# Node features ahead of the clamped count, on VectorE and in the load queue

### What is the reference?

```python
h = (x_flat @ W_gat).reshape(M, HEADS, NUM_EXPERTS)
a_src = (h * att_src).sum(-1)
a_dst = (h * att_dst).sum(-1)
e = jax.nn.leaky_relu(a_src[src] + a_dst[dst], negative_slope=0.2)
e_max = jax.ops.segment_max(e, dst, num_segments=M)
...
agg = jax.ops.segment_sum(msg, dst, num_segments=M)
```

### What does the change do?

VectorE computes the node features before it begins on the clamped count. The load queue issues the store of the features before it loads the keys for the count. TensorE's, ScalarE's and GpSimd's programs stay as they were, as does every instruction's work.

```diff
@@ load queue (block.sync) @@
             sp.dma_start(att[:, 0], ...).then_inc(loaded, 16)
             sp.dma_start(att[:, 1], ...).then_inc(loaded, 16)
-            clamped_count.sync(sp)
             sp.wait_ge(feat_ready, 2)
             sp.dma_start(node_dram.rearrange("(t p) f -> p t f", p=P), feat[:]).then_inc(stored, 16)
+            clamped_count.sync(sp)
             sp.wait_ge(stored, 17)
@@ VectorE (block.vector) @@
-            clamped_count.vector(dve)
             dve.wait_ge(loaded, 49)
             dve.wait_ge(t_ready, NCH + 1)
             chain(dve.tensor_copy(feat[:, :, H4:G20], t_ps[:]))
             for q in range(2):
...
             dve.tensor_copy(prod[:, 0:1], prod[:, 1:2]).then_inc(feat_ready, 1)
+            clamped_count.vector(dve)
```

### Where does the old version spend its time?

How to read it: one execution, slowest core, us unless ns; L and a number is a source line. 1 busy time by engine, 2 the same in 40 slices (tenths; PEclk the granted TensorE clock), 3 DMA queues, 4 the chain that set the end, 5 groups by cost and what they waited for, 6 DMA issues and landing times. The chain is left out here.

```text
span 2844.6 us, 38871 instructions
## 1 busy us (share of the span) xinstructions
PE 2535.8 (89%) x14508; PEld 1239.4 (44%) x14508; DVE 1882.1 (66%) x3081; ACT 1409.3 (50%) x1575; POOL 263.1 (9%) x248
## 2 busy tenths in 40 slices
PE   5885999999999999999885999797864998899998
PEld 3664222222222222222243555464542776566665
DVE  2564788888888888888636999454733665334663
ACT  1332999999999999999601111103300221223211
POOL 1211000000000000000020000022022311622000
PEclk9987999999999999999997999878976999999999
DMA  1113000000020000000102110000020000100000
GB/s 41 60 37 118 9 12 13 9 9 8 8 68 9 8 8 9 8 9 1 42 22 100 49 44 15 1 1 5 1 68 8 4 2 4 4 2 3 8 23 30
DMA packets 55106, 62.41 MB, mean 22 GB/s; under 512 B 19234, under 2 KB 45090, under 8 KB 54434
## 3 DMA queue, kind: packets, MB, share of 16 engines
q1 hardware_dynamic: 50594, 59.23, 6.3%
q0 software_dynamic: 4352, 1.06, 0.8%
HBM read 42.99 MB, written 17.27 MB: 21 GB/s over the span
## 5 line engine op out<-in xcount | busy, mean ns | idle before, releaser
L621 ACT ACTIVATE program_residual<-attention_s_ps,attention_neg_bound 128x1024 f32<-128x1024 f32 x684 | 712.9, 1117 | 37.2 <-PE attention_s_ps L539 20.6
L539 PE MATMUL attention_s_ps<-attention_q_stack,k_stacks 128*128 128x512 f16 x2048 | 521.6, 383 | 32.2 <-DMA attention_q_stack<-qk_scratch 23.8
L539 PEld LDWEIGHTS attention_s_ps<-attention_q_stack,k_stacks 128*128 128x128 f16 x2048 | 158.6, 98 | 514.9 <-ACT program_residual L621 241.7
L621 ACT ACTIVATE attention_probs<-attention_s_ps,attention_neg_bound 128x1024 f32<-128x1024 f32 x340 | 357.1, 1117 | 18.5 <-PE attention_s_ps L539 10.2
L551 PE MATMUL attention_o_ps<-program_residual,v_all 128*32 128x512 f32 x2736 | 329.0, 598 | 0.0
L645 DVE TENSOR_TENSOR attention_quad_sums<-attention_half_sums 128x1024 f32<-128x1024 f32 x256 | 313.6, 1225 | 8.8
L638 DVE TENSOR_TENSOR attention_half_sums<-program_residual 128x1024 f32<-128x1024 f32 x172 | 204.3, 1219 | 50.4 <-ACT program_residual L621 50.4
L638 DVE TENSOR_TENSOR attention_half_sums<-attention_probs,program_residual 128x1024 f32<-128x1024 f32 x172 | 204.3, 1219 | 43.7 <-ACT program_residual L621 43.7
L638 DVE TENSOR_TENSOR attention_half_sums<-program_residual,attention_probs 128x1024 f32<-128x1024 f32 x168 | 199.5, 1218 | 42.3 <-ACT attention_probs L621 42.3
L551 PE MATMUL attention_o_ps<-attention_probs,v_all 128*32 128x512 f32 x1360 | 163.5, 598 | 0.0
L2559 PE MATMUL dense_hidden_ps<-graph_normed,experts_w_sb 128*128 128x512 f32 x320 | 152.8, 602 | 10.3 <-ACT dense_hidden L2585 9.0
(11 more groups left out here) (449 smaller groups left out, 3350.7 us busy)
## 6 DMA issues: line engine op xcount, KB each, us to landing
k_stacks<-qk_scratch SPq DMA_DIRECT2D x64, 128.0 KB, 2.8
attention_q_stack<-qk_scratch SPq DMA_DIRECT2D x64, 128.0 KB, 2.8
expert_raw<-in_edges SPq DMA_DIRECT2D x16, 512.0 KB, 4.9
qkv_x_in<-in_x SPq DMA_DIRECT2D x8, 512.0 KB, 4.6
qk_scratch<-qkv_k_parts SPq DMA_DIRECT2D x32, 128.0 KB, 2.0
program_residual<-in_x SPq DMA_DIRECT2D x1, 4096.0 KB, 12.9
keys_scratch<-expert_key_chunk SPq DMA_DIRECT2D x8, 512.0 KB, 3.0
experts_w_sb<-in_ew SPq DMA_DIRECT2D x2, 2048.0 KB, 11.7
```

Source lines behind the costliest of these rows:

```text
L539: mm = nc.tensor.matmul(s_ps[:, n % AHEAD, i], kst[:, j, t * P:(t + 1) * P], qst[:, G % 2, j], start=True, stop=True)
L621: nc.scalar.activation(slot(n), s_ps[:, n % AHEAD], ACT.Exp, bias=nbias[:, h:h + 1], scale=1.0 / (QS * KS)).then_inc(exp_done, 1)
```

### What were the times without the change?

| | us |
|---|---|
| median of 3 runs | 2849.59 |
| lowest, highest | 2838.98, 2851.15 |
| the profiled execution, its time | 2846.36 |
| the profiled execution, its span | 2844.6 |
| TensorE busy in the span | 2535.8 (89%) |
| VectorE busy in the span | 1882.1 (66%) |
| ScalarE busy in the span | 1409.3 (50%) |

### What happened to the run time?

| | before | after |
|---|---|---|
| median, us | 2844.63 | 2857.44 |
| lowest, highest, us | 2833.8, 2854.72 | 2847.23, 2870.2 |
| executions | 19 | 19 |
| span of the profiled execution, us | 2844.6 | 2860.8 |

The account below looks back on a forecast made before the run. The stage's slowest program bounds it: after the change keys near 2165.5, one-hot blocks 12.4, matmuls 2.0 and tail 1.2 us end near 2181.6, against 2170.8 before. That 11 us on a 2846.4 us base gives 2857 us, range 2848 to 2867.

Parts of the forecast that it names:

- What bounds the stage: The stage ends with its slowest program: before, the features' store landing near 2170.8; after, the count's end near 2181.6.
- What the features win: Features on VectorE no longer wait for histogram matmuls (4.0 us) and a tail (1.2 us): 5 to 6 us earlier.
- The keys behind the store: The count's keys, issued behind the store in the same queue, land with or just behind it, near 2165.5.
- The one-hot blocks: The count's two blocks on VectorE, 12.4 us, run after the keys land, to 2177.9.
- The store: The store of the features lands 7.3 us after issue before the change; after it, near 2165.1.
- The histogram matmuls of the second block: TensorE's half of the matmuls after the last one-hot block: 2.0 us, or up to twice that from a rested TensorE.
- The tail: The count's last part after the histogram matmuls: 1.2 us, ending the stage at about 2181.6.
- the price if the keys overtook the store: Keys land about 1.7 us after their issue, near 2161, and the change costs 6 to 7 us.
- The base: Whole-kernel time before the change: the three runs and the profiled execution average 2846.4 us.
- The chances: For the whole kernel: faster 0.02, same 0.75, slower 0.23; a small loss, likely inside 0.5%.
- The case beyond 0.5%: Same chain with low-clock matmuls, slower handoffs, keys two us later than the store: 15 to 16 us, about 2865 us.

### Why was the prediction right, and where it missed?

**The cause.** The kernel became about 12 us slower (ratio 1.0042, interval 1.003 to 1.0054) because the clamped count, which ran on VectorE in the shadow of TensorE's feature matmuls, was moved behind the features, where nothing hides it, and because the loads of its keys were put in the queue behind the features' store. The stage, from the issue of its first load to the first instruction of the next stage, went from 55.71 to 66.94 us, and no later stage won it back (672.5 us from there to the end before, 674.0 after). With the keys loaded early and only VectorE's order changed, the stage took 59.85 us; so 7.1 of the 11.2 us went with the keys' place in the queue (6.7 of them are VectorE's wait for the keys; 0.4 lie in loads at the head of the stage, which differ from one profile to the next). The other 4.1 us are VectorE's order, and they are a balance. With the keys early, the two one-hot blocks run ahead of the features gave a stage of 50.70 us; with them behind the features it was 59.85. The blocks, with the constants that VectorE builds for them, therefore cost 9.15 us in the open. The 5.0 us between 55.71 and 50.70 are what the features win by not waiting for the end of the count: they start 6.4 us earlier, and the store then takes 8.7 us to land and not 7.3. Each of these lengths is one profile's, and parts that no edit touches differ between profiles by up to 0.5 us, the store's landing by up to 1.4.

**What bounds the stage: right.** The prediction said that before the change the store's landing ends the stage, and that after it the end of the count does. The traces agree: before, the store issued at 2163.54 landed in 7.3 us and the next stage began 1.2 us later; after, the store had landed some 16 us before the count's last copy at 2185.57.

**What the features win: right.** Five to six us were forecast. The first feature copy starts 43.35 us into the stage before and 37.34 us after, 6.0 us earlier. The profitable half of the change thus works as meant, but it shortens a branch that no longer ends last.

**The keys behind the store: right.** The forecast had the keys land with or just behind the store, 49.1 us into the stage; VectorE's first key instruction came at 50.0. That it is the store they wait for was an assumption then and is shown now: issued ahead of the store, the same loads landed in 1.7 us instead of 6.5 and the stage shrank by 6.6 us, from 66.94 to 60.33. The Trainium skill, "DMA: Bandwidth & Descriptors", section on queues, rings and completion order, says that the transfers of one issuing queue share one ring on each DMA engine, whose descriptors are consumed in ring order. By that, a small load behind 4096 small rows waits for them, and the trace agrees (6.5 against 1.7 us).

**The one-hot blocks: right.** The forecast took their length before the change, 12.4 us; after it they ran from 2169.92 to 2182.16, 12.2 us. VectorE's work kept its length, and only its place changed.

**Terms that were off.** The store was put at 7.3 us, from the one row of before; it took 8.6 after the change and 8.0 to 8.7 in three variants of the changed kernel. Those 1.3 us more than account for the keys' 0.9 us of delay; the store was also issued 0.3 us earlier in the stage than forecast. The histogram matmuls of the second block were allowed up to twice 2.0 us; they took 2.14, so the half us of that reserve that the sum contained was not needed. The price of 2.0 us was already one at a low clock for the most part, as the last section shows. The tail, from the end of the last matmuls to the end of the count's last copy, was put at 1.2 us and took 1.4. And the price if the keys overtook the store was put at 6 to 7 us; with their loads issued ahead of the store, the stage was 4.6 us longer than before the change, mainly because the keys were there 1.2 us earlier than taken and the sum held the unused reserve for slow matmuls. The errors in the forecast sum partly cancel: it had the stage's last work end 65.2 us into the stage and the measurement is 65.9, 11 us of loss against 11.2.

**The base.** The base of the forecast was the mean of the three first times and the profiled one. That mean is 2846.5 us, where 2846.4 was written; the median of 19 is 2844.63. The forecast of 2857 us met 2857.44, but with times that spread by 20 us the agreement within half a us is luck; what was forecast with reason is the 11 us.

**The chances.** The loss was given as likelier inside 0.5% than beyond it, and the ratio of 1.0042 is inside, with an interval that reaches 1.0054. The case beyond 0.5% asked for matmuls slow at a low clock, slower handoffs and keys two us behind the store. The granted clock was indeed low, 0.50 throughout the count, but the last 64 matmuls took 2.14 us all the same, and VectorE used the keys 0.3 us after the store's landing. Of that case's 15 to 16 us, 1 to 2 us stood for handoffs, for which no row was given.

### What carries over to other kernels?

Before moving an engine's work behind something "more urgent", look at what the engine would do with the time it gets: here VectorE had to wait for TensorE anyway, so the early place of the count cost the features nothing until its last wait, the one for TensorE's histogram. Split such a helper at its waits: put the part that needs no other engine in the idle time ahead, and only the part that waits for another engine behind the urgent work; that order took 50.70 us where, with the keys early as well, the whole count ahead of the features took 55.71 us and the whole count behind them 59.85. And in a load queue, a small load that starts a long chain belongs ahead of a store whose landing does not end the stage, even where both become ready at the same moment.

For a change of some microseconds in a kernel whose executions differ by 20, compare the stage's own length between two of its instructions; here it told apart variants whose whole times overlap. Look also at how much the parts that no edit touches differ between the profiles, since that is the error of such a comparison.

### What did the runs show of the hardware that was not expected?

**The histogram matmuls ran mostly at the low clock before the change too.** After the change the first 64 of them took 2.13 us in a stretch at a granted clock of 0.50 throughout (1.2 GHz), after TensorE had had almost nothing to do for 13.6 us:

```profile
2176.00:2178.40 2.40, 2.13 (x64) 2.00 (x64) 2.04 (x10) 0.00 (x0) 0.00 (x0) 0.50 0.00 0
```

Before the change 128 of them took 4.04 us from 2154.51, right behind the feature matmuls. Short stretches of the kernel before show the clock there (a count takes in every instruction that touches the stretch):

```profile
2150.00:2152.00 2.00, 2.00 (x9) 0.62 (x8) 0.00 (x0) 0.59 (x1) 0.00 (x0) 1.00 0.00 0
...
2153.00:2154.00 1.00, 0.41 (x4) 0.32 (x4) 0.00 (x0) 0.14 (x1) 0.00 (x0) 1.00 0.00 0
...
2154.50:2155.00 0.50, 0.48 (x16) 0.49 (x18) 0.00 (x0) 0.00 (x0) 0.00 (x0) 0.77 0.00 0
2155.00:2155.50 0.50, 0.50 (x25) 0.50 (x22) 0.00 (x0) 0.00 (x0) 0.00 (x0) 0.50 0.00 0
...
2157.00:2158.00 1.00, 1.00 (x42) 1.00 (x38) 0.00 (x0) 0.00 (x0) 0.00 (x0) 0.50 0.00 0
2158.00:2159.00 1.00, 0.59 (x22) 0.47 (x18) 0.33 (x2) 0.00 (x0) 0.00 (x0) 0.91 0.07 16
```

TensorE was busy throughout and at full clock (2.4 GHz) from 2150 to 2152, and busy for 0.41 us of the one from 2153. Half a us after the first histogram matmul the clock was at 0.50, it stayed there from 2155 to 2158, and it came back in the stretch in which they ended. With the one-hot blocks first and the features behind them, 128 of these matmuls took 4.08 us from 2156.97, at 0.50 from 2158 to 2160. So 31.6 ns each before the change and 33.3 after it are both mostly prices at the low clock. That fits a forecast that took the price of before and was nearly met at a clock of 0.50, and it leaves open what such a matmul costs at full clock.

The same store of 320 KB in rows of 80 bytes took 7.3, 8.0, 8.6, 8.6 and 8.7 us in the five profiled kernels. The keys behind it cannot be the reason, since 8.7 was measured with the keys loaded long before. What sets it was not found.
